# Layer 1 attention mask: added by VectorE per head together with the row maximum, instead of by a TensorE product

### Which function is being tuned?

```python
h = (x @ proj_kernel + proj_bias).reshape(b, n, H, C_HEAD)      # H = 8, C_HEAD = 32
lf = einsum('bnhc,hc->bnh', h, attn_fst)
ls = einsum('bnhc,hc->bnh', h, attn_snd)
logit = leaky_relu(lf[:, :, None, :] + ls[:, None, :, :], 0.2)
logit = where(G[..., None] == 1, logit, -9e15)
attn = softmax(logit, axis=2)
out = einsum('bijh,bjhc->bihc', attn, h)
...
# layer 0: three steps of  h = gru(A^T (h W_i), h);  layers 2 and 3: attention with one head
```

### What was edited?

The mask product of each layer 1 unit is gone; the product after it now opens the accumulation. After the leaky ReLU, VectorE executes one `tensor_tensor_reduce` per head: it writes -1 x (logit + mask) over the logits and the minimum of these values, which is the negated maximum, into `mtop`. The exponential takes its input with scale -1. The mask is `neg1`, bf16, 0 or -9e15. The scheduler's durations for a unit go from 690 to 470 ns on TensorE and from 600 to 840 ns on VectorE, and both tables of leanings have new values, so the orders of all engines are others.

```diff
-LEAN = [[1513265, 4656678, 173881], [16253, -13034, 2244641], ...
-PAIR_LEAN = [1245610, -3436, 1408674, -2018956, ...
+LEAN = [[636282, -1169516, 560588], [-670340, -1713866, -637422], ...
+PAIR_LEAN = [-2174281, 841469, -256293, -2042404, ...
...
-            spent = {..., "X": 690 if layer == 1 else cost(20, 168),
+            spent = {..., "X": 470 if layer == 1 else cost(20, 168),
...
-                task("dve", part, 600, me("act"))
+                task("dve", part, 840, me("act"))
...
-                    pe.matmul(bank[:], ident_b[:], neg1[p][:, g0 + k, :].unsqueeze(1).to_broadcast([P, HU, P]),
+                    pe.matmul(bank[:], row, sel16[:, HU * half:HU * (half + 1), :].rearrange("r a b -> r (a b)"),
                               start=True, stop=False, skip_group_check=True)
-                    pe.matmul(bank[:], row, sel16[:, HU * half:HU * (half + 1), :].rearrange("r a b -> r (a b)"),
-                              start=False, stop=False, skip_group_check=True)
...
-                        last = act.activation(e, e, ACT.Exp, bias=mtop[s][u % 2][:, h:h + 1],
+                        last = act.activation(e, e, ACT.Exp, bias=mtop[s][u % 2][:, h:h + 1], scale=-1.0,
...
                     dve.wait_ge(*taken)
+                    if layer == 1:
+                        mask = neg1[ITEMS[q][0]][:, ITEMS[q][1] + u // 2, :]
+                        for h in range(HU):
+                            e = prob[s][u % 2][:, h, :]
+                            last = dve.tensor_tensor_reduce(e, e, mask, -1.0, 3.0e38, ALU.add, ALU.min, mtop[s][u % 2][:, h:h + 1])
+                        last.then_inc(mtop_ready[s], 1)
+                        return
```

More of the change, by code:

```diff
@@ L112 @@
 IDENT_READY = 1600
-LEAN = [[1513265, 4656678, 173881], [16253, -13034, 2244641], [-1367378, 2152529, 2588646], [-1797917, 882177, 36488], [607023, -1428411, -2147343], [629068, -2124745, 1911906], [3590359, 1646090, -778489], [-673060, 2050164, 367366], [-669447, 1013920, 369190]]
-PAIR_LEAN = [1245610, -3436, 1408674, -2018956, -2771778, 1233468, 1088886, -1244905]
+LEAN = [[636282, -1169516, 560588], [-670340, -1713866, -637422], [-750001, -484311, -793539], [-371868, -692977, 2022910], [-363586, -1713642, -2048746], [-1049096, 575942, 2250855], [3159257, 1340565, 396561], [-249665, -434691, 703627], [1906799, -838782, 952381]]
+PAIR_LEAN = [-2174281, 841469, -256293, -2042404, -761285, -363005, -877751, -2473866]
 LOADS = (["wT_0", "wih_0", "wih_1", "wih_2", "xT_0", "vectors", "whh_0", "whh_1", "whh_2", "x_0", "adj_0", "xT_1", "x_1", "adj_1", "wT_1", "wT_2", "bias1"]
@@ L306, in tasks @@
                 deps += [att("dve", (2, "X", 0), 2)]
-            spent = {"T": cost(0, 218), "P": 748 if layer == 1 else 718, "R": cost(20, 56), "X": 690 if layer == 1 else cost(20, 168),
+            spent = {"T": cost(0, 218), "P": 748 if layer == 1 else 718, "R": cost(20, 56), "X": 470 if layer == 1 else cost(20, 168),
                      "Y": 436 if layer == 1 else cost(0, 109), "O": 750, "A": 218 if layer == 1 else cost(0, 432)}[kind]
```

### What did one profiled run look like?

How to read it: one execution, slowest core, us unless ns; L and a number is a source line. 1 busy time by engine, 2 the same in 40 slices (tenths; PEclk the granted TensorE clock), 3 DMA queues, 4 the chain that set the end, 5 groups by cost and what they waited for, 6 DMA issues and landing times.

```text
span 415.0 us, 10091 instructions; the slowest of 8 cores (412.4 to 415.0 us)
## 1 busy us (share of the span) xinstructions
PE 404.0 (97%) x3708; PEld 381.9 (92%) x3708; DVE 264.8 (64%) x676; ACT 274.8 (66%) x792; POOL 178.3 (43%) x425
## 2 busy tenths in 40 slices
PE   7999999999999999999999999999999999999993
PEld 6999999999999999999999999999999998889992
DVE  3776434765665667686646766774576567758873
ACT  2354424346788856757768866458775969999783
POOL 1052315233428244835524444651554413616665
PEclk9999999999999999999999999999999999999997
DMA  6830000110100000220000000000000000000002
GB/s 182 261 130 2 2 0 2 39 27 12 55 2 1 2 2 21 62 67 9 2 25 2 2 2 0 27 2 2 2 0 28 2 0 2 3 2 2 3 2 101
DMA packets 6815, 11.26 MB, mean 27 GB/s; under 512 B 880, under 2 KB 2288, under 8 KB 6768
## 3 DMA queue, kind: packets, MB, share of 16 engines
q1 hardware_dynamic: 6768, 10.63, 8.3%
HBM read 8.53 MB, written 2.10 MB: 26 GB/s over the span
## 4 chain that ended last, share of the span: by engine, by line
PE 94%; DVE 2%; DMA 2%; issue 1%; SPq 0%; POOL 0%; POOLq 0%; ACT 0%; DVEq 0%
PE gates_rz L789 11%; PE gates_rz L791 11%; PE gates_rz L790 11%; PE gates_ih L789 6%; PE gates_ih L790 5%; PE gates_ih L791 5%; PE node_bank L865 5%; PE node_bank L847 5%; PE att_bank L807 5%; PE att_bank L1002 3%; PE att_bank L1027 3%; PE att_bank L789 3%; PE att_bank L791 2%; PE att_bank L790 2%; PE node_bank L917 2%; PE att_bank L949 2%
## 5 line engine op out<-in xcount | busy, mean ns | idle before, releaser
L709 POOL TENSOR_TENSOR hn<-h_feat,tr 128x256 f32<-128x256 f32 x48 | 36.1, 752 | 70.9 <-ACT tr L1078 70.5
L789 PE MATMUL gates_rz<-h_hi,whh_hi 128*128 128x256 f32 x192 | 57.6, 300 | 0.5 <-issue 0.5
L789 PE MATMUL gates_rz<-u_hi,wc_hi 128*128 128x256 f32 x192 | 56.6, 295 | 0.0
L791 PE MATMUL gates_rz<-u_hi,wc_lo 128*128 128x256 f32 x192 | 53.7, 279 | 0.0
L791 PE MATMUL gates_rz<-h_hi,whh_lo 128*128 128x256 f32 x192 | 53.6, 279 | 0.0
L790 PE MATMUL gates_rz<-u_lo,wc_hi 128*128 128x256 f32 x192 | 53.6, 279 | 0.0
L790 PE MATMUL gates_rz<-h_lo,whh_hi 128*128 128x256 f32 x192 | 53.6, 279 | 0.0
L1107 ACT ACTIVATE prob<-prob,mtop 128x128 f32<-128x128 f32 x128 | 49.6, 392 | 2.8 <-DVE mtop L1317 2.7
L1251 DVE SCALAR_TENSOR_TENSOR hn<-tr,hn 128x256 f32<-128x256 f32 x48 | 22.8, 476 | 40.3 <-ACT hn L1073 40.2
L1067 ACT ACTIVATE tr<-gates_rz,half_b 128x256 f32<-128x256 f32 x48 | 22.7, 473 | 36.2 <-PE gates_rz L791 35.0
L789 PEld LDWEIGHTS gates_rz<-h_hi,whh_hi 128*128 128x128 f32 x192 | 36.2, 188 | 1.6 <-issue 1.6
(11 more groups left out here) (243 smaller groups left out, 1329.9 us busy)
## 6 DMA issues: line engine op xcount, KB each, us to landing
h_feat<-in_xT SPq DMA_DIRECT2D x8, 256.0 KB, 4.5
x_in<-in_x SPq DMA_DIRECT2D x8, 256.0 KB, 5.6
out<-result SPq DMA_DIRECT2D x7, 256.0 KB, 2.0
adj_in<-in_adj SPq DMA_DIRECT2D x8, 128.0 KB, 5.8
y<-in_wT SPq DMA_DIRECT2D x2, 256.0 KB, 5.6
xn<-in_wih SPq DMA_DIRECT2D x2, 256.0 KB, 5.0
y<-in_whh SPq DMA_DIRECT2D x2, 256.0 KB, 7.0
below<-in_wih SPq DMA_DIRECT2D x1, 256.0 KB, 3.9
```

What stands on the lines that cost most here:

```text
L709: pool.tensor_tensor(dd[c][:], h_feat[r][:, c, :], nn[c][:], ALU.subtract).then_inc(d_ready[c], 1)
L789: pe.matmul(o, w_hi, x_hi, start=start, stop=False, skip_group_check=True)
L791: return pe.matmul(o, w_lo, x_hi, start=False, stop=stop, skip_group_check=True)
```

### What were the times without the change?

| | |
|---|---|
| median of 3 | 416.12 us (416.03 to 416.88) |
| profiled execution: time, span of its slowest core | 416.77 us, 415.0 us |
| spans of all cores | 412.4 to 415.0 us |
| TensorE matmul busy | 404.0 us (97%) |
| TensorE weight load busy | 381.9 us (92%) |
| VectorE busy | 264.8 us (64%), 676 instructions |
| ScalarE busy | 274.8 us (66%) |
| GpSimd busy | 178.3 us (43%) |
| chain that ended last, by engine | TensorE 94%, VectorE 2%, DMA 2%, issue 1% |
| mean granted TensorE clock | 0.994 to 0.998 |

### What was predicted before the run?

The prediction took TensorE to bound the kernel where most of the change acts, until the fills start at 344.8 us. Its terms: 416.1 - 6.2 + 1.4 = 411.3 us, range 407.5 to 416.5 us.

### What happened to the run time?

Slower: a run takes 0.84% more time than it did.

The changed kernel takes 420.0 us against 416.31 us for the kernel before, measured beside it: a ratio of 1.0084 (95% interval 1.0072 to 1.0096), so by the ratio it is slower by 3.5 us. One of the six executions behind the 420.0 us was a slow one (478.71 us, one die at a granted clock of 0.81 to 0.85); the ratio leaves it out, and the median of the other five is 419.54 us. The forecast was 411.3 us.

The account below looks back on a forecast made before the run.

Parts of the forecast that it names:

- TensorE bounds the kernel until about 345 us: Before the fills start at 344.8 us, removed TensorE time shortens the kernel one for one: 28 x 0.22 = 6.2 us.
- VectorE's longer unit: Unit 1.16 us, 0.47 us more: room in the dense stretch; three units in the last 60 us cost 1.4 us.
- The sum for the code: Whole kernel: 6.2 us off for TensorE, 1.4 us added for VectorE, 416.1 to 411.3 us.
- New orders alone may move it by two microseconds either way.: Whole kernel: rebuilt engine orders shift the time by two microseconds either way, since nothing shows the old were good or bad.
- The strongest way to a slower kernel: Units: operation 0.45 not 0.29 us, VectorE 36 us more, TensorE waits a quarter: 419 us; chance of slower 0.16.

### Why was the prediction wrong?

The forecast was 411.3 us, the time 420.0 us against 416.3 us before. The main cause is the rebuilt order of work: it costs 7.4 us for the old code (424.29 against 416.93 us, measured with the old code in the new orders) and 7.7 us for the new code (420.0 against 412.3 us in the old orders; 8.1 us by the ratios to the kernel before). The change of the code taken alone saves 4.6 us. Two numbers are enough to do the harm: with the new code and the old leanings, changing only the scheduler's durations for a unit from 690 and 600 to 470 and 840 ns took the kernel from 412.3 to 424.06 us.

- **TensorE bounds the kernel until about 345 us, and 28 products of 0.22 us there come off one for one: 6.2 us.** Right in the fixed orders. With the mask left out altogether and the orders kept, the kernel took 410.76 against 416.93 us: 6.2 us. That run dropped all 32 products at once, so it confirms the sum and not which 28 carry it. The distance between the starts of two products gave the size; the recorded duration of 0.39 us would have said 11 us.
- **VectorE's longer unit costs nothing in the dense stretch, where it has room, and 1.4 us in the last 60 us, where three units stand on the path.** The size came out, the place did not, so the agreement is luck. With the mask on VectorE and the orders kept the kernel took 412.3 us, 1.5 us more than without a mask. But behind the last residual add of layer 0 both take the same 63.8 us on core 7. The time is lost before it: that add starts at 345.9 instead of 343.9 us on this core, and TensorE is idle for 1.8 instead of 0.8 us between 100 and 340 us. The terms were less exact too. The unit takes 0.94 us where nothing disturbs it, not 1.16, since the operations start 0.21 us apart; some operations take up to 0.86 us; the sum, 14.2 us more VectorE time instead of 15, came out near.
- **The sum for the code, 4.8 us less.** Measured in the old orders: 4.6 us less, with VectorE's term misplaced as said.
- **"New orders alone may move it by two microseconds either way."** This is the step that made the forecast fail. It was a bound without a row behind it, and the orders moved the time by 7.4 to 7.7 us, more than the whole gain of the code. Three builds with the new durations gave 420.0, 424.06 and 418.61 us, and the old order with the same code gave 412.3 us. None came within 6 us.
- **The strongest way to a slower kernel: the operation takes 0.45 us and TensorE, in its fixed order, waits for VectorE, 419 us.** The time is near, the cause is another. The operation takes 0.34 us in the mean, and the old orders absorb all but 1.5 us of it. VectorE's speed is not what the new orders suffer from: the old code with its short reduction is slowed by them as much.

How the time was lost is read by comparing core 7 of the same code in both orders, 409.7 and 417.1 us long. TensorE waits for 5.0 instead of 1.8 of the 240 us from 100 to 340 us, and the last gate product of layer 0 starts 2.4 us later. From there to the last residual add it takes 4.4 us longer. ScalarE executes four exponentials and VectorE two mask units of other items ahead of the last pair's GRU operations, and TensorE transposes eight heads' exponentials before it adds the new state, which had been complete for 0.5 us by then (1.6 us with the old code in the new orders, where 46 fills stand ahead as well). Behind the add 0.6 us are lost. The fill products take part: with 102 fewer the changed kernel took 418.47 us, 1.6 us less by the ratios, and the part behind that add is shorter by 1.7 us. Some 6 us of the orders' price stay with 334 fills, about as many as the 344 of the old orders, so they come from how the real work is ordered. How the loss spreads differs from one rebuilt order to the next: with a third set of leanings (418.61 us) TensorE is idle on core 7 for only 0.7 of the 240 us, and the loss lies between the last gate product and the last add, 17.6 us against 6.9.

TensorE's busy time concealed this. It was 404.0 us before and 404.2 us after, as 92 fills more took the place of 32 products. The Trainium skill ("Trainium Kernel Development and Optimization", section Performance Expectations) calls matmul busy time a bad metric for how close a kernel is to roofline, as matmuls are pipelined; in this trace it misleads as well, for another reason, the fills. It names MFU (the matmul work as a share of what the peak rate allows) and the weight loads' busy share as the good ones. Here the loads do not tell either: their busy time rose from 381.9 to 384.6 us, since the fills load weights too. The count of fills, 344 against 436, did tell.

Left open: whether some set of leanings for the new durations reaches or beats 412.3 us. Only three builds with them were timed. Why the scheduler builds worse orders from these durations is open too. And no run moved a single item of the orders, so how the 2.4 and 4.4 us arise is read from the timelines and not from a run that gives them back.

### What carries over to other kernels?

A kernel whose engines follow orders built by a heuristic has two changes in every edit: the operation and the order. Time them apart, by keeping the old order for the new code, before judging either; here the old order kept 4.6 us that the rebuilt one turned into a loss of 3.5. And where fills pad a busy engine, count the work without them.

### What did the runs show of the hardware?

A VectorE operation with two inputs can be held up by GpSimd. Timeline of the changed kernel, slowest core:

```profile
146.29 0.28 DVE L1319 CUSTOM_DVE_ANT_0 prob<-prob,neg 128x128 f32<-128x128 f32 x1
146.29 0.86 POOL L719 TENSOR_TENSOR h_lo<-h_feat,h_hi 128x256 fp32r<-128x256 f32 x1
146.50 0.08 DVE L1319 DVE_READ_ACCUMULATOR2_ANT mtop<- 128x1 f32 x1
146.50 0.81 DVE L1319 CUSTOM_DVE_ANT_0 prob<-prob,neg 128x128 f32<-128x128 f32 x1
...
147.24 0.28 DVE L1319 CUSTOM_DVE_ANT_0 prob<-prob,neg 128x128 f32<-128x128 f32 x1
```

The operation that starts while GpSimd's is under way takes 0.81 instead of 0.28 us and ends 0.16 us after it (147.15 to 147.31 us). On this core 17 of the 128 operations take 0.37 us or more, and each of them started while GpSimd was executing an operation over 256 columns; a few short ones did so too, as the first line shows. Over the kernel the median is 284 ns and the mean 338 ns, so the long ones take about 128 x 0.054 = 6.9 us of VectorE's time. The reduction with one input that it replaces stayed at 687 ns or less in the kernel before. The Trainium skill ("SBUF — State Buffer", section Who interferes with whom) states that a VectorE instruction with two SBUF inputs contends with a GpSimd instruction that reads SBUF, and the trace agrees. No run here isolated it.

The same rows show that consecutive VectorE operations overlap in the records: each lasts 0.28 us, and undisturbed they start 0.21 us apart, with the 0.08 us read of the accumulator starting together with the next one and adding nothing.
